# Moving the packed key rows straight from the parts, and the order of the steps around the first maxima

## The diff under test

- K's rows no longer go through DRAM. Each term of each head is one transfer, from 16 partitions of `k_part` to every third of 48 partitions of `kpack`. For group 0 the same is done with Q's first chunk. SyncE issues half of group 0's transfers and GpSimd the other half; SyncE issues those of groups 1 to 3. The other groups' Q still goes through DRAM.
- Before the first maximum only three of V's thirteen pieces are made. The other ten, in halves, and the transposes of x's second chunk come between maxima (`BETWEEN`). The filler matmuls before the first maximum go from 24 to 2, and those between maxima are used only once the steps are all issued.
- The statistics of x's last three chunks come on VectorE after the splits of K and before the first maximum. The normalisation of these chunks moves from VectorE to ScalarE, between its other work.
- The splits of K's second half move from VectorE to GpSimd, that of Q's first piece from GpSimd to VectorE.
- The load of wo comes later, that of V's bias is issued by SyncE, the rows of ones are copied later, and an unused table (`sel`) is gone.

```diff
-    POOL_SPLITS = [0, 2]
-    STATS_AT = (13, 14, 20)
-    LN_AT = 8
+    POOL_SPLITS = [0, 5, 6, 7, 8]
+    V_EARLY = 3
+    BETWEEN = [ "q 0 1", "v 3", "v 4", "v 5", "v 6", "x_t 1", "v 7", "q 1 0", "v 8", "q 1 1", "x_t 2", "v 9",
+               "q 2 0", "v 10", "q 2 1", "x_t 3", "v 11", "q 3 0", "v 12", "q 3 1"]
+    ONES_AFTER = ("v", 6, 0)
+    NORMAL_AFTER = {("v", 3, 0): 1, ("v", 5, 0): 2, ("q", 1, 0): 3}
-    KEEP_FIRST = (24, 2)
+    KEEP_FIRST = (2, 2)
...
+        K_MOVES = 2 * GP * NT
+        def move_q(eng, j, a, p, landed):
+            rows = slice((2 * j + a) * D, (2 * j + a + 1) * D)
+            for t in [t for t in range(NT) if TERMS_Q[t] == p]:
+                eng.dma_start(qbuf[HALF * a + t:HALF * a + KR:NT, j, :].bitcast(fp32),
+                              q_part[rows, "hl".index(p), 0, 0:QC].bitcast(fp32)).then_inc(landed, 16)
+        def move_k(eng, g, j, a, p, landed):
+            b, r = divmod(g * HG + 2 * j + a, HB)
+            for t in [t for t in range(NT) if TERMS_K[t] == p]:
+                eng.dma_start(kpack[HALF * a + t:HALF * a + KR:NT, g * GP + j, :].bitcast(fp32),
+                              k_part[r * D:(r + 1) * D, "hl".index(p), b, :].bitcast(fp32)).then_inc(landed, 16)
+        def first_rows(eng, j, halves, landed):
+            eng.wait_ge(high_s, STAGED.index(("q", 0, 0)) + 1)
+            for a in halves:
+                move_q(eng, j, a, "h", landed)
+            wait_split(eng, STAGED.index(("q", 0, 0)))
+            for a in halves:
+                move_q(eng, j, a, "l", landed)
+            eng.wait_ge(fills_s, 3)
+            for p in "hl":
+                wait_k(eng, 0, p)
+                for a in halves:
+                    move_k(eng, 0, j, a, p, landed)
...
-                store_k(b, 0, half[0], kstored_s[groups[0]])
...
-                load_k(groups[0])
...
+            for j in range(GP):
+                first_rows(sp, j, [0], first_s[j])
+            store_q(0, 0)
+            for g in range(1, NG):
+                for p in "hl":
+                    wait_k(sp, g * HG // HB, p)
+                    for j in range(GP):
+                        for a in range(2):
+                            move_k(sp, g, j, a, p, left_s[g])
...
+                if i == BY_POOL[1]:
+                    for j in range(GP):
+                        first_rows(pool, j, [1], first_p[j])
...
+                if i and PRE[i - 1] in NORMAL_AFTER:
+                    c = NORMAL_AFTER[PRE[i - 1]]
+                    act.wait_ge(off_s0, 1)
+                    for t in range(c * TQ, (c + 1) * TQ):
+                        act.activation(xs[:, t, :], xs[:, t, :], ACT.Identity, bias=off_x[:, t - TQ:t - TQ + 1],
+                                       scale=rstd[:, t:t + 1]).then_inc(xn_a, 1)
...
-                    for t in range(TQ, TT):
-                        dve.tensor_scalar(xs[:, t, :], xs[:, t, :], mv[:, t, 0:1], rstd[:, t:t + 1],
-                                          ALU.subtract, ALU.mult).then_inc(xn_v, 1)
...
+            for c in range(1, NC):
+                dve.wait_ge(x_s[c], 16)
+                layer_stats(range(c * TQ, (c + 1) * TQ))
+            dve.wait_ge(sqrt_s, 2)
+            link(dve.reciprocal(rstd[:, TQ:TT], sd[:, TQ:TT]))
+            dve.scalar_tensor_tensor(off_x[:, :], mv[:, TQ:TT, 0], -1.0, rstd[:, TQ:TT],
+                                     ALU.mult, ALU.mult).then_inc(off_s0, 1)
...
+                if unit == 0 and (t, quarter) == (0, 0):
+                    pe.wait_ge(first_s[j], 2 * NT * 16)
+                    pe.wait_ge(first_p[j], 2 * NT * 16)
...
-                upto = min(len(steps), len(steps) * (n + 1) // (NFIRST - 6))
+                upto = min(len(steps), len(steps) * (n + 1) // (NFIRST - 4))
...
-                keep_first(KEEP_FIRST[1] if made == upto else 0)
+                e = 2 * (n + 1 - NFIRST) + LEAD
+                keep_first(KEEP_FIRST[1] if made == len(steps) and e < 0 else 0)
```

More of the change, by code:

```diff
@@ L195, in cross_attention_then_expert_ffn @@
         x_high = over("xn_t", 0, "x_high", [P, CB, TOK], f32r)
-        sel = sb("sel", [H, CB, P])
         wo_sb = sb("wo_sb", [P, CB, C])
@@ L214, in cross_attention_then_expert_ffn @@
         newton = sb("newton", [P, 4, FIRST_TILES])
+        off_x = sb("off_x", [P, TT - TQ])
         den_flat = sb("den_flat", [P, H * QC // P])
@@ L228, in cross_attention_then_expert_ffn @@
         top_at = sb("top_at", [1, 8], u32)
-        k_dram = nc.dram_tensor("k_terms", (C, NT, KEYS), fp32, kind="Internal").ap()
         den_dram = nc.dram_tensor("denominators", (NC - 1, H, QC), fp32, kind="Internal").ap()
@@ L247, in cross_attention_then_expert_ffn @@
         x_s = [sem(f"x_loaded{n}") for n in range(NC)]
+        bv_s = sem("value_bias_loaded")
         small_s = sem("small_loaded")
@@ L251, in cross_attention_then_expert_ffn @@
         ident_s = sem("ident_ready")
-        sel_s = sem("selection_half_ready")
         fills_s = sem("fills_ready")
         v_s = sem("v_biased")
+        first_s = [sem(f"pair{j}_first_half_moved") for j in range(GP)]
+        first_p = [sem(f"pair{j}_second_half_moved") for j in range(GP)]
+        off_s0 = sem("offsets_ready")
+        xn_a = sem("xn_ready_act")
         krows_s = sem("rows_of_ones_ready")
@@ L266, in cross_attention_then_expert_ffn @@
         parts_p = sem("parts_ready_pool")
-        kstored_s = [sem(f"k_stored{g}") for g in range(NG)]
         qout_s = [sem(f"q_parts_stored{n}") for n in range(NC)]
@@ L335, in cross_attention_then_expert_ffn @@
         NEED = len(PRE)
-        PRE += [("k", n, 1) for n in range(len(KN))] + [("v", n, 0) for n in range(KT)]
-        PRE += [("x_t", 1, b) for b in range(CB)]
+        PRE += [("k", n, 1) for n in range(len(KN))] + [("v", n, 0) for n in range(V_EARLY)]
         GAP = len(PRE)
-        PRE += [("q", 0, 1)]
-        for n in range(1, NC):
-            PRE += [("q", n, 0)] + [("x_t", n + 1, b) for b in range(CB) if n + 1 < NC] + [("q", n, 1)]
+        for item in BETWEEN:
+            kind, n, *b = item.split()
+            PRE += [(kind, int(n), c) for c in (range(CB) if kind == "x_t" else [int(x) for x in b] or [0])]
+        assert len(set(PRE)) == len(PRE)
         def pre_bank(i):
@@ L450, in span, with wait_k @@
             return (KO[n], KN[n]) if kind == "k" else (n % QR * QC, QC)
+        K_MOVES = 2 * GP * NT
[9 more added lines that the diff above has]
+                              k_part[r * D:(r + 1) * D, "hl".index(p), b, :].bitcast(fp32)).then_inc(landed, 16)
+        def wait_k(eng, b, p):
+            eng.wait_ge(high_s, STAGED.index(("k", len(KN) - 1, b)) + 1)
+            for n in range(len(KN) if p == "l" else 0):
+                wait_split(eng, STAGED.index(("k", n, b)))
+        def first_rows(eng, j, halves, landed):
[10 more added lines that the diff above has]
+                    move_k(eng, 0, j, a, p, landed)
         @block.sync
@@ L481, in _ @@
                 load_x(n)
[L482 to L500, removed]
+            sp.dma_start(b_row[:, :], bv_in.partition_broadcast(P)).then_inc(bv_s, 16)
             def store_q(n, b):
@@ L541, in move_att @@
                                  att_raw[j * COL:j * COL + D, g, :]).then_inc(left_s[g], 16)
[L543 to L549, removed]
-                store_k(b, 0, half[0], kstored_s[groups[0]])
[L551 to L558, removed]
-                load_k(groups[0])
-                if b == 0:
-                    sp.wait_ge(qout_s[0], 32)
[L562 to L567, removed]
+            for j in range(GP):
[7 more added lines that the diff above has]
+                            move_k(sp, g, j, a, p, left_s[g])
+                if g == 1:
+                    sp.wait_ge(qout_s[0], 32)
+                    load_q(g, 0)
+            for j in range(GP):
+                sp.wait_ge(first_s[j], 2 * NT * 16)
+                sp.wait_ge(first_p[j], 2 * NT * 16)
+            sp.sem_inc(left_s[0], K_MOVES * 16)
+            sp.sem_inc(q_s[0], 32)
             store_q(0, 1)
@@ L571, in _ @@
                 load_q(g, 0)
+            sp.dma_start(wo_sb[:, :, :], wo_in.rearrange("(b p) n -> p b n", p=P)).then_inc(wo_s, 16)
             sp.wait_ge(max_s, turn_at(0) + 1)
@@ L580, in _ @@
             for g in range(NG):
-                sp.wait_ge(left_s[g], 32)
+                sp.wait_ge(left_s[g], K_MOVES * 16)
             def chunk(c, last):
@@ L636, in _ @@
                                    pattern=[[-1, P]], channel_multiplier=1).then_inc(ident_s, 1)
[L637 to L646, removed]
             pool.memset(eps_sb[:, :], EPS).then_inc(fills_s, 1)
@@ L652, in _ @@
             pool.wait_ge(fills_s, 3)
[L653 to L657, removed]
             pool.memset(v_all[:, :, :], 1.0).then_inc(fills_s, 1)
@@ L668, in _ @@
                                    ALU.subtract).then_inc(parts_p, 1)
[L670 to L682, removed]
+            for i in range(NEED, len(PRE)):
```

(76 more changed lines are left out.)

## What the kernel has to compute

```python
q = layernorm(x) @ wq + bq
k = ctx @ wk + bk
v = ctx @ wv + bv
align = softmax(q k^T / 4)          # for each of the 16 heads
x = x + (align v) @ wo + bo
top = argmax(layernorm(x).mean(tokens) @ Wr + br)
x = x + relu(layernorm(x) @ W1[top] + b1[top]) @ W2[top] + b2[top]
```

## The kernel as it stood

| what | before |
|---|---|
| time, median of 3 runs | 753.57 us (753.41 to 753.89) |
| the profiled execution's own time | 753.35 us |
| its span in the trace | 751.6 us |
| TensorE busy | 737.2 us (98%) |
| VectorE busy | 593.2 us (79%) |
| ScalarE busy | 534.9 us (71%) |
| GpSimd busy | 83.5 us (11%) |
| granted TensorE clock | 9 tenths or more in all of 40 slices |

### Profiler output for the unedited kernel

The page is one execution under the profiler, slowest core; times in us unless marked ns, Lnnn a source line. Parts: engine busy times, 40 slices in busy tenths (PEclk is TensorE's granted clock), DMA queues, the critical chain, the costliest instruction groups (busy, mean ns, idle before and its releaser), DMA issues.

```text
span 751.6 us, 14876 instructions
## 1 busy us (share of the span) xinstructions
PE 737.2 (98%) x6074; PEld 395.7 (53%) x6074; DVE 593.2 (79%) x801; ACT 534.9 (71%) x997; POOL 83.5 (11%) x111
## 2 busy tenths in 40 slices
PE   5999999999999999999999999999999999999998
PEld 4754444444444444444444444445444445779988
DVE  2758889999999999999999999999998047754341
ACT  3612278888888888889888888988888865383450
POOL 5421214100000021000002100000210000062000
PEclk9999999999999999999999999999999999999999
DMA  9888780000101010010102001010100000020011
GB/s 235 217 164 225 199 298 10 23 24 8 31 2 32 9 53 24 8 30 3 32 5 56 24 8 31 2 31 3 39 3 8 10 2 9 19 101 1 29 36 50
DMA packets 23908, 39.31 MB, mean 52 GB/s; under 512 B 4731, under 2 KB 13764, under 8 KB 23840
## 3 DMA queue, kind: packets, MB, share of 16 engines
q1 hardware_dynamic: 21022, 33.97, 17.1%
q0 software_dynamic: 1792, 4.18, 1.9%
q10 hardware_dynamic: 1026, 0.21, 0.2%
HBM read 22.27 MB, written 13.50 MB: 48 GB/s over the span
## 4 chain that ended last, share of the span: by engine, by line
PE 94%; DVE 3%; DMA 2%; ACT 1%; issue 0%; SPq 0%; ACTq 0%
PE ps L1252 29%; PE ps L1232 23%; PE ps L1214 17%; PE ps L1324 3%; PE ps L1189 2%; PE ps L1289 2%; PE ps L1443 2%; PE ps L1442 2%; PE ps L1441 2%; PE ps L1421 2%; PE ps L1422 2%; PE ps L1426 2%; PE ps L1172 2%; PE ps L1178 1%; PE ps L1148 1%; DVE part_max L953 1%
## 5 line engine op out<-in xcount | busy, mean ns | idle before, releaser
L953 DVE TENSOR_REDUCE part_max<-ps 128x2 f32<-128x804 f32 x512 | 483.1, 991 | 38.2 <-PE ps L1214 30.7
L806 ACT ACTIVATE r_p<-ps 128x512 f32<-128x512 f32 (+1 forms) x832 | 441.6, 596 | 82.7 <-PE ps L1232 64.4
L1252 PE MATMUL ps<-r_p,v_all 128*32 128x256 f32 (+2 forms) x3200 | 252.5, 398 | 0.8 <-ACT r_c L788 0.3
L1232 PE MATMUL ps<-r_kq 50*128 50x512 f32 (+1 forms) x832 | 228.5, 457 | 0.0
L1214 PE MATMUL ps<-r_kq 48*128 48x402 f32 x1024 | 217.9, 397 | 0.8 <-DVE part_max L953 0.8
L1232 PEld LDWEIGHTS ps<-r_kq 50*128 50x128 f32 (+1 forms) x832 | 107.1, 180 | 116.9 <-ACT r_p L806 89.8
L1214 PEld LDWEIGHTS ps<-r_kq 48*128 48x128 f32 x1024 | 99.5, 184 | 81.8 <-issue 45.1
L1252 PEld LDWEIGHTS ps<-r_p,v_all 128*32 128x32 f32 (+1 forms) x3200 | 67.9, 108 | 102.2 <-issue 66.8
L1116 DVE TENSOR_TENSOR hid<-r_c,hid 128x512 fp32r<-128x512 f32 x32 | 24.7, 780 | 35.9 <-ACT hid L852 35.7
L865 ACT ACTIVATE r_c<-ps,b_sb 128x512 f32<-128x512 f32 x32 | 21.9, 687 | 27.2 <-PE ps L1426 24.6
L1443 PE MATMUL ps<-w_high,hid 128*128 128x256 f32 x128 | 36.0, 281 | 0.0
(11 more groups left out here) (123 smaller groups left out, 464.3 us busy)
## 6 DMA issues: line engine op xcount, KB each, us to landing
r_kq<-q_terms SPq DMA_DIRECT2D x32, 192.0 KB, 3.6
r_kq<-k_terms SPq DMA_DIRECT2D x8, 600.4 KB
q_terms<-q_part SPq DMA_DIRECT2D x8, 512.0 KB, 4.5
k_terms<-k_part SPq DMA_DIRECT2D x4, 800.5 KB, 11.0
xs<-in_x SPq DMA_DIRECT2D x4, 512.0 KB, 13.1
q_terms<-q_part SPq DMA_DIRECT2D x8, 256.0 KB, 4.6
xs<-in_x POOLq DMA_DIRECT2D x1, 2048.0 KB, 12.1
out_x<-xs SPq DMA_DIRECT2D x16, 128.0 KB, 1.8
```

The costliest lines, as they stand in the source:

```text
L806: act.activation(probs[0:rows, s % PR, j, :], ps[0:rows, e % NE, :], ACT.Exp, scale=SCALE).then_inc(prob_s, 1)
L953: dve.reduce_max(part_max[:, unit % 2, :, j, t, quarter], ps[:, bank:bank + 2, 0:MW], AX.X).then_inc(max_s, 1)
L1232: pe.matmul(ps[0:rows, e % NE, :], kpack[half, pair, kt * P:kt * P + rows], qbuf[half, pair, :], start=True, stop=True).then_inc(score_s, 1)
L1252: last = pe.matmul(ps[j * COL:(j + 1) * COL, V_BANK, cols], v, probs[0:rows, s % PR, j, cols], start=(kt == 0), stop=(kt == KT - 1 and par ...
```

## A guess before measuring

Before the attention loop a chain binds, not engine throughput: K's packed rows must be in place, then VectorE takes one maximum after another. 753.6 - 13.7 (earlier first maximum) + 0.5 (ScalarE waits) = 740.4 us, range 737 to 745.5.

## Timing with the edit

The kernel now needs 1.7% less time.

| what | before | changed |
|---|---|---|
| median | 753.49 us | 741.66 us |
| the runs | 752.71 to 753.89 us | 740.61, 741.0, 742.33 and 769.69 us |
| mean granted clock | 1.0 (later runs of it) | 0.995, 0.995, 0.993 and 0.951 |
| span of the profiled execution | 751.6 us | 738.6 us |
| first reduction of a maximum starts | 46.17 us | 32.47 us |

The ratio is 0.9833, with a 95% interval of 0.9803 to 0.9863; it leaves out the run of 769.69 us, whose clock was lower, and to which the experiments come back.

The account below looks back on a forecast made before the run.

Parts of the forecast that it names:

- The first maximum near 32 us: Before the attention loop: TensorE free at 30.5 us, VectorE near 32; first maximum about 32 instead of 45.7, 13.7 earlier.
- The moved steps cost little between maxima: Between maxima: TensorE's two matmuls (0.45 us) and V's half piece (0.44), replacing fillers, against VectorE's 997 ns per maximum.
- 0.5 us given back to waits on ScalarE, which normalises x: Among the moved steps between maxima: waits on ScalarE, which now normalises x, add 0.5 us to the time.
- The way to the other side: the clock falls: First 48 maxima: fewer fillers lower the clock, slots about 1.8 us instead of 1.04, giving 776 us; slower 0.05.

## Afterwards

### Why the prediction was right, and where it was not

The prediction was 740.4 us (737 to 745.5); the median was 741.66 us, and the change is faster by 1.7%. The main cause of the outcome: K's rows no longer take the way through DRAM, and ten of V's thirteen pieces no longer stand ahead of the first maximum, so that it comes 13.7 us earlier (VectorE's first reduction at 32.47 us against 46.17). Nearly all of that reaches the end (751.6 - 738.6 = 13.0 us of span). The 13.7 us take both parts of the change, the direct moves of K's rows and the later pieces of V:

- With the rows of K and Q's first rows sent through DRAM again, and the order of the steps left as changed, TensorE waited 13.4 us for the last load and the first reduction came at 45.4 us. With that wait filled so that the clock held, the run at the changed kernel's clock took 753.57 us, as long as the kernel before.
- With direct moves but all of V ahead of the maxima, the first reduction came at 39.5 us, 6.65 us earlier than before and 7.05 later than in the changed kernel. But the first score of the loop came at 84.14 us, against 80.66 in the changed kernel and 96.46 in the kernel before. So of the 15.8 us by which the loop starts sooner, V's move is worth only 3.5. The other 12.3 come without it: 6.65 up to the first maximum, and 5.7 in the stretch behind it, where the maxima then have neither fillers nor pieces of V between them. This is read from one trace of each; all four times of that kernel had half clock in them.

**The first maximum near 32 us.** Right, but by errors that cancelled. TensorE was expected to be free at 30.5 us and was at 28.9; VectorE's statistics were to end near 30.3 and ended at 27.9. Of this, 1.7 us is a shift that the prediction did not have: the last six of K's eight pieces start at 18.11 us instead of 19.80. Some 0.6 us of the shift is the load of the context (its second block is transposed from 9.21 us, not 9.80); the other 1.1 varies between executions. In eight profiles of kernels that are the same up to there, these pieces start between 17.82 and 19.31 us. So about 1 us of the 13.7 is luck of the profiled execution. The rest of VectorE's lead comes from the statistics no longer standing between K's splits. Against that, the sum left out the offsets of x (made of its means for the normalisation), an instruction on 12 elements per partition that held VectorE from 29.84 to 32.55 us, behind the reciprocal that ended at 29.8.

**The moved steps cost little between maxima.** Right as a result: the stretch to the first score went from 50.3 to 48.2 us. The working missed. It had half a piece of V at 0.44 us, which with 0.45 for the maximum's matmuls fits into the 0.997 us that a maximum holds VectorE. In the trace a slot (a maximum's matmuls and the half piece behind them) is 0.38 + 0.63 = 1.01 us, in which TensorE is never idle, so TensorE sets the pace; a slot with two fillers took 1.04. Against slots with nothing in them V's halves do cost something: with V ahead of the maxima the stretch took 44.6 us.

**0.5 us given back to waits on ScalarE, which normalises x.** This is the step that failed: the place was wrong, and the size too small. Of TensorE's idle time between the maxima, 1.8 of 2.0 us was for VectorE. The loss is at the start of the loop, where ScalarE waits for GpSimd's last difference of Q and TensorE for ScalarE. From the first score to the feed-forward layer it takes 563.2 us instead of 560.6. With the waits filled by matmuls that nobody reads, it takes 561.1 and the kernel 740.04 us (739.69 to 740.09), so 2.1 of the 2.6 us are TensorE's half clock, and 0.5 stays with the wait. That the total came out close is luck in part, since a gain between the maxima and this loss nearly cancel: 13.7 + 2.1 - 2.6 = 13.2 us up to the feed-forward layer.

**The way to the other side: the clock falls.** It was priced at 776 us for a half clock in the whole stretch of the maxima and given 5% for slower. The mechanism is real, but it does not start in the slots that lose their fillers, and it is not rare. While V's halves stand in the fillers' slots the clock holds at 1.00 from 34 to 80 us; it falls after TensorE's short waits of 1 to 2 us. In ten runs of the changed kernel the time was 740.6 to 742.9 us six times, at a clock of 0.993 to 0.995, and 754.5 to 769.7 us four times, at 0.951 to 0.973; three of these were slower than the median of the kernel before by over 0.2%. A chance of 5% was too small for that. The price was fair: with the steps ended two items sooner, one execution had the half clock for 58 us of the stretch of the maxima, which took 72.5 us instead of 48.2. What it did in these 58 us takes 33.7 at full clock, so a slot was 1.7 times as long, as 1.8 to 1.04 us is (an estimate; with more half clock in the loop that run took 778.95 us). The Trainium skill, "TensorE: Matmul & The Clock Gate", section "What's actually happening", has the slow clock as the default and activity as what releases it, with 1.2 and 2.4 GHz as the two levels. The traces agree in kind: the stretches here show 1.00, 0.50 and means of the two.

### What to carry to other kernels

When a chain of transfers and an engine's work both end before the same instruction, taking away the one that ends sooner shows nothing (the order of V alone), and taking away the later one shows only the distance to the other (6.65 of 13.7 us for the direct moves alone); look at what would be last if one of them were gone, and change both. Then ask what the moved work costs where it went: of the 7.05 us that V's move gained at the first maximum, 3.5 were left at the loop. Filler matmuls are part of the schedule: when real work takes their place, look for each wait of TensorE that this leaves bare, an early one and a late one here, and fill it to its length; two fillers in a wait of 1.84 us were no help, eight were. Read the granted clock of every single run before comparing times, since a median over two levels of it measures neither version.

### What the runs showed of the hardware

**The half clock is far longer than the wait that precedes it, and its length varies.** After idle times of 0.93 and 1.84 us at the loop's start, with some matmuls between them, it lasted about 6.8 us in one execution of the changed kernel (84.3 to 91.1 us) and about 40 us in another (83.7 to 124), with TensorE busy for nearly all of it. After an idle time of 1.46 us near 34 us it lasted from about 34.5 to 92 us in one trace, while a wait of 1.47 us there left the clock at 1.00 in another. What decides the length no run here shows.

**The first products of an execution take a varying time.** The four matmuls of K's first piece (128x401), near 11 us, took 1.99 to 2.88 us in eight profiles of kernels that are the same up to there, and 2.88 in the kernel before; the four of the next piece (128x400), near 15 us, took 1.56 us in all nine. The granted clock in the profile's rows reads 1.00 throughout. What sets the time no run here shows; with the context's load, which lands up to 0.5 us sooner or later, it moves the start of V's pieces by up to 1.5 us.

**A tiny VectorE instruction seems to wait for GpSimd.** The offsets of x (two inputs in SBUF, 128x12) took 0.61 us when issued at 31.05 us beside GpSimd additions that ended at 31.62, 2.71 us from 29.84 beside GpSimd work that ended at 32.53, and 5.72 us from 29.87 when GpSimd went on adding until about 35.1. The first two ended within 0.05 us of GpSimd's last addition, the third 0.5 us after it, while GpSimd was issuing two transfers. That GpSimd holds it up is read from the traces alone; no run moved the instruction. The Trainium skill, "SBUF — State Buffer", section "SBUF: two separate sides", describes such a thing: one pair of ports is shared by GpSimd and by a VectorE instruction with two SBUF inputs, and is held exclusively for the whole of an instruction. The traces agree, and here the hold lasted over several GpSimd instructions in a row: in the changed kernel it cost the first maximum about 1.5 us, an estimate, since TensorE's first product ended by 30.98 us at the latest and the reduction started at 32.47.
